# The gated b2 rows of a mixture of experts: made inside the loop of expert tiles, not behind it

### What is the reference?

```python
def _moe_mlp(xn, gate_w, w1, b1, w2, b2):
    T = xn.shape[0]
    logits = xn @ gate_w
    top_logits, top_idx = jax.lax.top_k(logits, TOP_K)
    top_gates = jax.nn.softmax(top_logits, axis=-1)
    gates = jnp.zeros((T, EXPERTS), xn.dtype).at[jnp.arange(T)[:, None], top_idx].set(top_gates)
    h = jax.nn.gelu(jnp.einsum('td,edh->teh', xn, w1) + b1, approximate=False)
    y = jnp.einsum('teh,ehd->ted', h, w2) + b2
    return jnp.einsum('ted,te->td', y, gates)
...
    return x + moe_out
```

### Which lines change?

b2 and one tile's gates get space of their own, and b2 is loaded ahead of the experts. For tile 0 the gates are turned, multiplied by b2 and added before the loop's first transpose; for tiles 1 to 9 this is done inside the loop, one tile of 125 tokens for each expert tile, through banks 4 and 7. Experts 3 to 6 are loaded once the first gather has landed. A conversion of the gathers' indices moves behind the gates.

```diff
@@ -1949,6 +1949,8 @@
         which = g.sb(c, "moe_which", [1, 2, TILES], F32)
         which_i = g.sb(c, "moe_which_i", [1, 2, TILES], I32)
         b1_sb = g.sb(c, "moe_b1", [P, NE, HT], F32)
+        b2_sb = g.sb(c, "moe_b2", [NE, D], F32)
+        gate_row = g.sb(c, "moe_gate_row", [NE, TT], F32)
         n_ids = [0]
 
         def ids(n):
@@ -1973,6 +1975,7 @@
         gated = g.sem("moe_gated")
         counted = g.sem("moe_counted")
         listed = g.sem("moe_listed")
+        gate_s = g.sem("moe_gate_s")
         list_kept = g.sem("moe_list_kept")
         which_s = g.sem("moe_which_s")
         fetched = [g.sem(f"moe_fetched{i}") for i in range(2)]
@@ -1995,9 +1998,6 @@
         summed = g.sem("moe_summed")
         out_stored = g.sem("moe_out_stored")
         ps = g.psum
-        tail = w[:, place(1):place(0) + 1].rearrange("p e n -> p (e n)")
-        b2_sb = tail[0:NE, 0:D]
-        gate_rows = tail[0:NE, D:D + N]
         picks = w[0:TT, 0:4].rearrange("p e n -> p (e n)")[:, 0:PAIRS * D].rearrange("p (n t d) -> p n t d", n=2, d=D)
 
         with nc.Block() as block:
@@ -2008,19 +2008,19 @@
                     sp.dma_start(w[:, place(e), W1N:WN].rearrange("p (k m) -> p k m", k=HT), w2_v[:, e]).then_inc(w_loaded[e], 16)
 
                 sp.dma_start(rows[:, :], logits_dram).then_inc(logits_loaded, 16)
+                sp.dma_start(b2_sb[:, :], b2).then_inc(b2_loaded, 16)
                 for e in (0, 1, 2):
                     load_expert(e)
                 sp.dma_start(b1_sb[:, :, :], b1.rearrange("e (m f) -> f e m", f=P), allow_slow_non_contiguous=True).then_inc(b1_loaded, 16)
                 load_expert(7)
                 sp.wait_ge(list_kept, 1)
                 sp.wait_ge(which_s, 1)
+                sp.wait_ge(fetched[0], 16)
                 for e in (3, 4, 5, 6):
                     load_expert(e)
                 for i in range(TILES):
                     sp.wait_ge(down_kept, i + 1)
                     sp.dma_start(down_dram[i * T:(i + 1) * T, :], slots[:, 2 + i % 2]).then_inc(down_stored[i % 2], 16)
-                sp.wait_ge(down, TILES)
-                sp.dma_start(b2_sb, b2).then_inc(b2_loaded, 16)
                 for t in range(NT):
                     sp.wait_ge(summed, t + 1)
                     for p0, p1 in SPRAY:
@@ -2121,34 +2121,41 @@
                                            start=(m == 0), stop=(m == HT - 1))
                     op.then_inc(down, 1)
 
+                def turn_gates(t):
+                    if t == 0:
+                        pe.wait_ge(gate_s, 1)
+                    else:
+                        pe.wait_ge(bias_added, t)
+                    pe.transpose(ps[7][0:NE, 0:TT], gates[:, t], g.ident[0:TT, 0:TT]).then_inc(gates_turned, 1)
+
+                def biases(t):
+                    pe.wait_ge(gates_kept, t + 1)
+                    if t == 0:
+                        pe.wait_ge(b2_loaded, 16)
+                    for h in range(2):
+                        op = pe.matmul(ps[(4, 7)[h]][0:TT, 0:HID], gate_row[:, :], b2_sb[:, h * HID:(h + 1) * HID], start=True, stop=True)
+                    op.then_inc(biased, 1)
+
                 pe.wait_ge(list_kept, 1)
                 pe.wait_ge(which_s, 1)
+                turn_gates(0)
+                biases(0)
                 turn_x(0)
                 before = None
                 for i in range(TILES):
                     at = pe.value_load(which_i[0:1, 0, i:i + 1], min_val=0, max_val=NE - 1)
                     first(i, at)
+                    if 1 <= i < NT:
+                        turn_gates(i)
                     if i + 1 < TILES:
                         turn_x(i + 1)
                     if i >= 1:
                         second(i - 1, before)
+                    if 1 <= i < NT:
+                        biases(i)
                     turn_hid(i)
                     before = at
                 second(TILES - 1, before)
-
-                pe.wait_ge(down_kept, TILES)
-                for t in range(NT):
-                    op = pe.transpose(ps[2 + t // 4][0:NE, (t % 4) * TT:(t % 4 + 1) * TT], gates[:, t], g.ident[0:TT, 0:TT])
-                op.then_inc(gates_turned, 1)
-                pe.wait_ge(gates_kept, 1)
-                pe.wait_ge(b2_loaded, 16)
-                for t in range(NT):
-                    if t >= 2:
-                        pe.wait_ge(bias_added, t - 1)
-                    for h in range(2):
-                        op = pe.matmul(ps[(0, 1, 5, 6)[2 * (t % 2) + h]][0:TT, 0:HID], gate_rows[:, t * TT:(t + 1) * TT],
-                                       b2_sb[:, h * HID:(h + 1) * HID], start=True, stop=True)
-                    op.then_inc(biased, 1)
 
             @block.scalar
             def _(act):
@@ -2173,16 +2180,19 @@
 
                 act.wait_ge(b1_loaded, 16)
                 act.wait_ge(which_s, 1)
+                def keep_gates(t):
+                    act.wait_ge(gates_turned, t + 1)
+                    act.activation(gate_row[:, :], ps[7][0:NE, 0:TT], ACT.Copy).then_inc(gates_kept, 1)
+
+                keep_gates(0)
                 for i in range(TILES):
                     e = act.value_load(which_i[0:1, 1, i:i + 1], min_val=0, max_val=NE - 1)
                     if i >= 1:
                         keep_down(i - 1)
+                    if 1 <= i < NT:
+                        keep_gates(i)
                     make_hid(i, e)
                 keep_down(TILES - 1)
-                act.wait_ge(gates_turned, 1)
-                for b, (t0, t1) in enumerate(((0, 4), (4, 8), (8, NT))):
-                    op = act.activation(gate_rows[:, t0 * TT:t1 * TT], ps[2 + b][0:NE, 0:(t1 - t0) * TT], ACT.Copy)
-                op.then_inc(gates_kept, 1)
 
             @block.vector
             def _(dve):
@@ -2255,10 +2265,11 @@
                 dve.tensor_copy(which_i[:, :, :], which[:, :, :]).then_inc(which_s, 1)
                 dve.wait_ge(listed, 1)
                 dve.tensor_copy(tokens_i[:, :], ps[4][0:T, 0:TILES]).then_inc(list_kept, 1)
-                step(dve.tensor_copy(slot_pair_i[:, :, :], slot_pair[:, :, :]))
                 step(dve.tensor_tensor(gates[:, :, :], diff[:, :, :], top[:, :, 2:3].broadcast_to([TT, NT, NE]), ALU.mult))
+                dve.sem_inc(gate_s, 1)
                 step(dve.tensor_tensor(of_gates[:, :, :, :], choice[:, :, :, :], gates[:, :, :].unsqueeze(1).broadcast_to([TT, 2, NT, NE]), ALU.mult))
                 step(dve.tensor_reduce(gate_pair[:, :, :], of_gates[:, :, :, :], AX_X, ALU.add))
+                step(dve.tensor_copy(slot_pair_i[:, :, :], slot_pair[:, :, :]))
 
                 def keep_x(i):
                     dve.wait_ge(x_turned, i + 1)
@@ -2268,6 +2279,14 @@
                         op = dve.tensor_copy(x_tile[:, i % 2, 3 * h:3 * h + 3], ps[h][:, 0:HID].rearrange("p (k n) -> p k n", k=3))
                     op.then_inc(x_kept, 1)
 
+                def add_bias(t):
+                    dve.wait_ge(biased, t + 1)
+                    for h in range(2):
+                        op = dve.tensor_tensor(x_rows[:, t, h * HID:(h + 1) * HID], x_rows[:, t, h * HID:(h + 1) * HID],
+                                               ps[(4, 7)[h]][0:TT, 0:HID], ALU.add)
+                    op.then_inc(bias_added, 1)
+
+                add_bias(0)
                 keep_x(0)
                 for i in range(TILES):
                     dve.wait_ge(up, i + 1)
@@ -2276,13 +2295,9 @@
                     dve.tensor_copy(up_rows[:, i % 2], ps[2][0:T, 0:HID]).then_inc(up_kept, 1)
                     if i + 1 < TILES:
                         keep_x(i + 1)
-
-                for t in range(NT):
-                    dve.wait_ge(biased, t + 1)
-                    for h in range(2):
-                        op = dve.tensor_tensor(x_rows[:, t, h * HID:(h + 1) * HID], x_rows[:, t, h * HID:(h + 1) * HID],
-                                               ps[(0, 1, 5, 6)[2 * (t % 2) + h]][0:TT, 0:HID], ALU.add)
-                    op.then_inc(bias_added, 1)
+                    if 1 <= i < NT:
+                        add_bias(i)
+
                 for t in range(NT):
                     dve.wait_ge(bias_added, t + 1)
                     for m in range(2):
```

### What does the profiler show before the change?

One profiled execution on the slowest core, in us unless ns is written; L12 is line 12 of the kernel. 1 busy time (PEld: TensorE's weight loads), 2 busy tenths in 40 slices (PEclk: granted clock), 3 DMA queues, 4 the chain that ended last, 5 costly groups with the idle time before them and its releaser, 6 DMA issues. The chain is left out here.

```text
span 3329.1 us, 34768 instructions
## 1 busy us (share of the span) xinstructions
PE 2835.7 (85%) x10998; PEld 1859.5 (56%) x10999; DVE 1859.9 (56%) x3016; ACT 774.9 (23%) x1376; POOL 83.2 (3%) x102
## 2 busy tenths in 40 slices
PE   6887499977888858899999976999999998786996
PEld 4565376654344344555677743666666666454663
DVE  7887289962999962600356554544545546453114
ACT  1112111100556531100011124233232232111110
POOL 0000000000000000000000001000000000001113
PEclk9998699988999968999999987999999999897996
DMA  1000201111111101000100010000000000117225
GB/s 50 0 0 0 106 30 58 49 70 72 50 50 53 46 8 33 33 0 0 37 27 20 11 33 16 16 0 15 15 0 15 15 0 0 52 48 271 89 95 158
DMA packets 93703, 136.81 MB, mean 41 GB/s; under 512 B 18106, under 2 KB 70288, under 8 KB 93385
## 3 DMA queue, kind: packets, MB, share of 16 engines
q1 hardware_dynamic: 86995, 117.61, 10.4%
q0 software_dynamic: 6640, 18.32, 1.8%
HBM read 111.00 MB, written 24.83 MB: 41 GB/s over the span
## 5 line engine op out<-in xcount | busy, mean ns | idle before, releaser
L886 PE MATMUL bank<-gat_ring,ft_one 125*128 125x418 f32 x720 | 279.0, 528 | 69.8 <-DVE gat_ring L836 69.8
L1749 PE MATMUL bank<-att_prob,att_v 125*128 125x418 f32 x720 | 285.9, 513 | 2.7 <-ACT att_raw L1807 2.7
L1862 DVE TENSOR_REDUCE att_top<-bank 125x1 f32<-125x418 f32 x360 | 203.4, 589 | 144.2 <-PE bank L1721 139.6
L1814 ACT ACTIVATE att_prob<-bank 125x418 f32<-125x418 f32 x360 | 162.7, 521 | 419.6 <-PE bank L1739 419.3
L886 PEld LDWEIGHTS bank<-gat_ring,ft_one 125*128 125x128 f32 x720 | 130.1, 191 | 216.8 <-issue 109.1
L253 PE MATMUL bank<-y_mem,hot_dst 125*125 x1125 | 213.7, 343 | 36.0 <-DVE y_mem L201 33.4
L253 PEld LDWEIGHTS bank<-y_mem,hot_dst 125*125 x1125 | 152.6, 136 | 95.9 <-issue 56.5
L1029 DVE CUSTOM_DVE_ANT_0 counts_T<-a_wide,no_edge 125x1250 bf16<-125x1250 f32 x120 | 174.9, 1458 | 54.2 <-DMA a_wide<-a_rows_dram 35.1
L201 DVE TENSOR_SCALAR y_mem<-node_ids,edge_cols 125x1250 f16 x375 | 202.9, 541 | 0.0
L1873 DVE RECIPROCAL att_inv<-att_raw 64x1250 f32<-64x1250 f32 x12 | 95.5, 7960 | 174.6 <-ACT att_raw L1807 174.6
L799 ACT ACTIVATE gat_ring<-gat_ring,a_cols 125x1250 f32<-125x1250 f32 x120 | 159.3, 1335 | 131.5 <-DVE gat_ring L831 130.6
(11 more groups left out here) (392 smaller groups left out, 4169.2 us busy)
## 6 DMA issues: line engine op xcount, KB each, us to landing
moe_w<-in_L_ffn_w_dram SPq DMA_DIRECT2D x16, 1152.0 KB, 14.1
moe_down_dram<-moe_slots SPq DMA_DIRECT2D x27, 384.0 KB, 2.3
a_wide<-a_rows_dram SPq DMA_DIRECT2D x12, 610.4 KB
u_wide<-uv_rows_dram SPq DMA_DIRECT2D x12, 610.4 KB
v_wide<-uv_rows_dram SPq DMA_DIRECT2D x12, 610.4 KB
counts_T<-in_L_mix_w_qkv_dram SPq DMA_DIRECT2D x18, 384.0 KB
mix_w<-in_L_mix_W_qkv_dram SPq DMA_DIRECT2D x18, 384.0 KB, 3.9
att_w<-in_L_ffn_qkv_w_dram SPq DMA_DIRECT2D x18, 384.0 KB, 4.3
```

The lines of the kernel that those rows point to most:

```text
L886: op = pe.matmul(ps[3 * h + n][:, 0:w], ft_one[:, h, j], ring[:, i % SLOTS, c0:c0 + w], start=(j == 0), stop=(j == NT - 1))
L1749: op = pe.matmul(ps[n][:, 0:wd], v[:, j, h:h + 2], prob[:, i % 2, c0:c0 + wd], start=(j == 0), stop=(j == NT - 1))
L1862: dve.tensor_reduce(top[:, s % MC // NC, s % NC:s % NC + 1], ps[6 + s % 2][0:TT, 0:wd], AX_X, ALU.max).then_inc(reduced, 1)
```

### What were the times without the change?

| | us |
|---|---|
| median of 3 runs | 3331.26 (3331.1 to 3332.76) |
| the profiled execution | 3330.81 |
| its span | 3329.1 |
| first gather of the loop issued | 3023.55 |
| last matmul of the loop ends, about | 3274.6 |
| ten transposes of the gates behind the loop (L2141), TensorE | 1.23 |
| their three copies (L2184), ScalarE | 1.30 |
| first gather of down rows issued | 3278.72 |
| last of the bias adds (L2283) begins | 3304.40 |
| a gather's issue (L2065) on GpSimd before the gated adds (L2292) begin | 1.18 to 1.20 |
| last two such issues, beside the gated adds | 1.72 and 1.78 |
| last gated add (L2292) ends, about | 3325.95 |

### Did it help?

Run time went up by 0.81%.

The changed kernel takes 3359.78 us (median of 4 runs, 3357.98 to 3362.51) against 3332.01 us before: 27.8 us more, a ratio of 1.0081, 95% interval 1.0065 to 1.0097. The profiled execution took 3362.51 us, the longest of the four, with a span of 3360.8 us.

The account below looks back on a forecast made before the run. TensorE was to bound the expert loop, the gathers of down rows the end. Loop 23.5 us, less 7 behind it and 3.5 at the first gather: 13 us slower, 3344 us; range 3335 to 3355 us.

Parts of the forecast that it names:

- the new wait: In the loop, tiles 1 to 9: bias matmuls wait for ScalarE's copy, about 1.2 us of idle TensorE a tile.
- The work moved into the loop costs its full time: In the loop, tiles 1 to 9: one transpose (about 0.12 us) and four matmul passes (1.29 us) add to the time.
- TensorE keeps the loop's clock: In the loop, bias matmul passes take 0.32 us each, not the 0.65 us they took behind the loop.
- The less favourable case: In the loop, bias matmuls run at the lower clock: about 3356 us; no chance of its own given.
- The end of the kernel gains 7 us: Behind the loop 26 us of bias matmuls leave, gathers of down rows become the limit: 7 us gained, not 9.
- The first gather gains 3.5 us: Ahead of the loop, the first gather takes about 3.9 us instead of 7.39 us: 3.5 us gained.

### Why was the prediction wrong?

The direction was right, the size was not: 13 us were forecast, the kernel became 27.8 us slower, and the time lies above the range. The main cause is the new wait in the loop of expert tiles. TensorE, which bounds that loop, waits in nine tiles for a copy of the gates that ScalarE makes only after another job, and behind this wait its clock falls in six of them. With the copy put ahead of that job and nothing else altered, the kernel took 3341.82 us instead of 3359.78 us, and the loop grew by 15.6 us, the moved work's own time, instead of 36.3 us.

**The work moved into the loop costs its full time, as TensorE bounds it: right, a little small.** The forecast was 1.4 us a tile for a transpose and four matmul passes. Without the wait a tile took 10.47 us instead of 8.73 us, so 1.74 us. The passes took 1.48 us instead of 1.29 us, and the turns behind them 0.48 us instead of 0.33 us.

**The new wait: right.** About 1.2 us of idle TensorE in nine tiles was forecast, 1.09 us was measured. Together with the work it was to cost 23.5 us, and a tile without a slow clock took 2.9 us more, 26.1 us for nine.

**TensorE keeps the loop's clock: this step failed.** It was stated for the bias matmuls, and these did run near the loop's rate. But the sum took for granted, and put at nothing, that the matmuls that were there already stay as they were behind the new wait. In six tiles the next twelve matmuls, those by w1, took 5.16 to 5.57 us instead of 3.87 us, with the granted clock at 0.60 over the slow stretch; 10.2 us in all. The less favourable case named in the forecast, 3356 us, was slow bias matmuls; that it lies near the measured time is luck, as these were not slow. With the output stores held back, which leaves the loop's code as it is, six tiles were slow again, not all of them the same ones, and the loop took 277.05 us instead of 277.02 us.

Two runs show what it took. With the bias matmuls in place but no wait, the granted clock was 1.00 over the tiles concerned; with a wait of 0.95 us in the kernel before and no bias matmuls, it was 1.00 as well; only both together brought it down, to 0.89 over 92 us. What it is about the pair, the eight rows of the bias matmuls or something else in them, was not tried and stays open. The Trainium skill, "TensorE: Matmul & The Clock Gate", section "A second HAM failure mode: psum-queue depth-cycling", tells of a bf16 kernel, cycling through banks, whose TensorE "micro-idles between MM groups frequently enough" for the clock to go back and forth between its two levels. The slow tiles here agree with that in part: the clock goes back and forth with no idle time above 1.1 us. The run with the wait alone shows that a short idle time in each tile need not do it.

**The end of the kernel gains 7 us: mis-sized, 1.9 us in the profiled execution.** The forecast let the last gather land 8.3 us after its issue, as before, and took off 2 us for slower issues beside the adds and for the stores. The issues cost little: the last one came 33.5 us behind the loop's last matmul instead of 33.1 us. But its gather landed only after 15.0 us. The stores begin earlier now and share the DMA engines with the gathers, and the engines are full (share 1.03 and 1.04) from 3330 to 3350 us. With the stores held back the last gather landed after 7.6 us, but the stretch behind the loop took 58.1 us instead of 52.6 us (the kernel 3370.14 us, in one run), since the stores' bytes then came behind it. The same 11.55 MB of gathers and stores move before and after the change. Beside the 26 us of bias matmuls, 5.44 MB of them had moved. From the first of these gathers to the end it took 50.4 us with the matmuls there, and 48.5 us without. The Trainium skill, "DMA: Bandwidth & Descriptors", section "Issuing engines are not separate DMA queues", says that transfers started from SyncE and GpSimd run on the same 16 DMA engines and interleave. The median landing of 11.8 us with the stores among the gathers and 7.6 us without agrees. The size of this gain differs between executions: with the copy of the gates put first, where the code behind the loop is the same, the gathers landed after 9.9 us in the median and the stretch took 49.3 us, 5.2 us less than before.

**The first gather gains 3.5 us: right.** The loop began 3.45 us sooner after the issue of the first gather in the changed kernel, and 3.35 us sooner with only the later load of experts 3 to 6 put into the kernel before, where the kernel took 3329.53 us instead of 3332.54 us.

The sum in the profiled executions: 26.1 + 10.2 - 1.9 - 3.45 = 31.0 us, where 23.5 - 7 - 3.5 = 13 us was forecast. Of the 18 us between them the clock is 10.2 us, the end 5.1 us and the tile 2.6 us.

### What carries over to other kernels?

Before work is moved into a loop that one engine bounds, the order of every other engine that hands something to the new work has to be read: a copy of 0.25 us that stands behind a job waiting for the bounding engine makes that engine wait, and swapping the two gave back 18 us here. A short wait in a full TensorE costs more than its length: 0.95 us cost 1.75 us in one kernel, and together with matmuls over only eight rows it also cost the clock of the matmuls behind them. And work taken from the end of a kernel is worth only the time that the transfers beside it leave free: 26 us of matmuls were taken away here, and the end came 1.9 us sooner in one execution and 5.2 us in another.

### What did the runs show of the hardware that was not expected?

The granted clock of TensorE fell although TensorE was never idle for more than 1.1 us at a stretch in those tiles, and it fell behind the idle time, while TensorE was busy: 1.00 from 3061.30 to 3063.10 us, during the bias matmuls, and 0.60 from 3063.10 to 3066.50 us, during full matmuls. In the kernel before, a wait of 0.95 us added to nine tiles, without bias matmuls, left the clock at 1.00 and yet made the instructions behind it 0.8 us longer, in the turns, the gap before the first matmul and the first matmuls themselves. Behind the loop the DMA engines were nearly full already in the kernel before, with shares of 0.87 and 0.85 beside the bias matmuls, from 3285 to 3305 us, and 0.97 in the 10 us behind them: 11.55 MB of gathers and stores went at a mean of 222 GB/s before and 236 GB/s after the change.
